# A recommender tower: waits between gathers, and the first lookup's ids spread by TensorE

**Profile.** The page is one execution under the profiler, slowest core; times in us unless marked ns, Lnnn a source line. Parts: engine busy times, 40 slices in busy tenths (PEclk is TensorE's granted clock), DMA queues, the critical chain, the costliest instruction groups (busy, mean ns, idle before and its releaser), DMA issues.

```text
span 102.1 us, 2509 instructions
## 1 busy us (share of the span) xinstructions
PE 96.7 (95%) x977; PEld 81.0 (79%) x977; DVE 72.7 (71%) x160; ACT 61.2 (60%) x147; POOL 62.1 (61%) x69
## 2 busy tenths in 40 slices
PE   5999998999999999999999999989999899998991
PEld 2345765888888888888878999979999799997981
DVE  3089999999999999999980899941536702399120
ACT  5056628597993993983516999942556533196220
POOL 5877777777777778777676767777777730000000
PEclk9999999999999999999999999999999999999999
DMA  1799598998897989999121222222222110000000
GB/s 42 165 400 398 155 316 159 356 319 207 243 303 215 268 297 145 357 381 301 48 51 51 56 53 56 53 55 51 58 51 58 51 51 0 10 0 0 6 0 1
DMA packets 6636, 14.78 MB, mean 145 GB/s; under 512 B 1824, under 2 KB 2336, under 8 KB 6624
## 3 DMA queue, kind: packets, MB, share of 16 engines
q1 hardware_dynamic: 4704, 10.68, 33.6%
q0 software_dynamic: 1920, 3.94, 13.9%
HBM read 14.61 MB, written 0.00 MB: 143 GB/s over the span
## 4 chain that ended last, share of the span: by engine, by line
PE 72%; DVE 16%; DMA 4%; issue 3%; ACT 3%; SPq 0%; DVEq 0%
PE gram_ps L580 14%; PE gram_ps L548 11%; PE gram_ps L543 9%; PE mlp_ps L606 7%; PE turn_ps L561 7%; PE mlp_ps L543 6%; PE mlp_ps L548 6%; DVE hot L500 6%; PE mlp_ps L654 6%; DVE z_sb L280 4%; DMA ids_bc<-in_ids_t_dram 4%; DVE lower_sb L507 3%; PE mlp_ps L585 3%; ACT z_sb L280 2%; DVE hot L496 2%
## 5 line engine op out<-in xcount | busy, mean ns | idle before, releaser
L401 POOL DMA_INDIRECT emb<-in_tbl_dram,ids_sb x60 | 60.7, 1012 | 20.1 <-issue 15.2
L500 DVE TENSOR_SCALAR hot<-ids_bc,row_f 125x1024 fp32r<-125x1024 int32 x43 | 30.4, 764 | 0.0
L280 DVE COPY z_sb<-gram_ps 32x128 f32<-32x128 f32 (+1 forms) x64 | 17.0, 266 | 11.0 <-PE gram_ps L580 10.1
L280 ACT COPY z_sb<-gram_ps 32x128 f32<-32x128 f32 (+1 forms) x64 | 15.6, 244 | 6.6 <-PE gram_ps L580 5.8
L543 PE MATMUL gram_ps<-hot,upper_sb 125*128 125x512 f32 x64 | 17.1, 409 | 0.0
L548 PE MATMUL gram_ps<-hot,lower_sb 125*128 125x512 f32 x64 | 16.3, 397 | 0.4 <-DVE lower_sb L507 0.4
L580 PE MATMUL gram_ps<-embT 128*64 128x56 f32 x512 | 16.3, 223 | 0.2 <-ACT embT L444 0.2
L580 PEld LDWEIGHTS gram_ps<-embT 128*64 128x64 f32 x512 | 15.5, 138 | 1.2 <-issue 0.9
L428 ACT CAST upper_sb<-tbl_sb 125x512 fp32r<-125x512 f32 (+1 forms) x22 | 12.9, 638 | 5.9 <-DMA tbl_sb<-in_hot_tables_dram 4.9
L548 PEld LDWEIGHTS gram_ps<-hot,lower_sb 125*128 125x128 f32 x64 | 11.8, 188 | 3.8 <-DVE lower_sb L507 1.4
L543 PEld LDWEIGHTS gram_ps<-hot,upper_sb 125*128 125x128 f32 x64 | 11.3, 188 | 3.3 <-DVE hot L500 0.8
(11 more groups left out here) (53 smaller groups left out, 76.0 us busy)
## 6 DMA issues: line engine op xcount, KB each, us to landing
tbl_sb<-in_hot_tables_dram SPq DMA_DIRECT2D x9, 512.0 KB, 5.8
ids_bc<-in_ids_t_dram SPq DMA_DIRECT2D x11, 256.0 KB, 4.8
emb<-in_tbl_dram,ids_sb POOLq DMA_INDIRECT x60, 4.4
w1p_sb<-in_w_pairs_dram SPq DMA_DIRECT2D x1, 768.0 KB, 8.0
tbl_sb<-in_hot_tables_dram SPq DMA_DIRECT2D x1, 640.0 KB, 6.8
tbl_sb<-in_hot_tables_dram SPq DMA_DIRECT2D x2, 256.0 KB, 4.6
w_sb<-in_W_top_dram SPq DMA_DIRECT2D x1, 512.0 KB, 10.3
bot_sb<-in_bottom_t_dram SPq DMA_DIRECT2D x1, 256.0 KB, 6.0
```

Source lines behind the costliest of these rows:

```text
L280: last = copy(dst.rearrange("p w b (k q) -> p w b k q", k=2), own)
L401: pool.indirect_dma_start(emb[:, t % 2, s, :], None, tbls[f], bass.IndirectOffsetOnAxis(ids_sb[:, t, f:f + 1], 0))\
L500: nc.vector.tensor_scalar(hot[0:OP, blocks(i, NHOT, r, 2), :], ids_bc[0:OP, a, :, :], rows[0:OP, r:r + 1], None, ALU.is_equal).then_inc(ho ...
```

**Old kernel.**

- time, median of 3: 103.8 us (103.59 to 103.9)
- profiled execution: its time, its span: 103.91 us, 102.1 us
- PE busy: 96.7 us (95%)
- DVE, ACT, POOL busy: 72.7, 61.2, 62.1 us
- chain that ended last: PE 72%, DVE 16%, DMA 4%, issue 3%, ACT 3%
- granted TensorE clock: 90% of full speed or more in all 40 slices

**Task.**

```
e = stack([tbl_0[ids[:, 0]], ..., tbl_25[ids[:, 25]]], axis=1)        # 512 x 26 x 128
all_emb = concatenate([bottom[:, None, :], e], axis=1)                # 512 x 27 x 128
gram = einsum('bfd,bgd->bfg', all_emb, all_emb)
z = gram[:, triu_i, triu_j]                                           # 351 pairs
h = concatenate([z, bottom], axis=1)                                  # 479 columns
h = maximum(h @ W_top1 + b_top1, 0)                                   # 512
h = maximum(h @ W_top2 + b_top2, 0)                                   # 256
y = h @ W_top3                                                        # 1
```

**Patch.** Two parts. More gathers wait: from the 38th of the 60 on, 20 instead of 12 name a stage of TensorE, among them single turns, and several of the stages are other ones than before. The ids of the first lookup are loaded as one row of 512 numbers on one partition; VectorE casts the row, TensorE multiplies a column of ones with it twice, which puts the ids on all partitions in two banks of PSUM. VectorE reads one bank for its first two one-hots, ScalarE copies the other to SBUF for the rest. The products of zeros are 5 before and 5 behind this, instead of 17.

```diff
--- before.py
+++ after.py
@@ -55,15 +55,18 @@
 NBT = len(BATCHES)
 
 PACE = {4 + 3 * n: ("hot", n) for n in range(1, NO + 1)}
-PACE.update({39: ("gram", 1), 41: ("gram", 2), 43: ("gram", 3), 45: ("gram", 4), 47: ("l1", 1), 49: ("l1", 2),
-             51: ("l2", 1), 53: ("gram", 5), 55: ("l1", 3), 57: ("gram", 6), 58: ("l1", 4)})
+PACE.update({37: ("turn", 10), 39: ("gram", 1), 40: ("turn", 11), 41: ("gram", 2), 42: ("gram", 3),
+             43: ("turn", 13), 45: ("gram", 4), 46: ("l1", 1), 47: ("turn", 14), 48: ("l1", 2), 49: ("turn", 15),
+             50: ("l2", 1), 51: ("gram", 5), 52: ("l3", 1), 53: ("l1", 3), 54: ("turn", 16), 55: ("gram", 6),
+             57: ("l1", 4), 58: ("turn", 17), 59: ("l2", 2)})
 NBANK = 2
 NTBL = 3
 
 NHOT = 3
 HR = 8
 NPAIR = 3
-WARM = 17
+
+WARM = (5, 5)
 
 GH = 16
 NH = Q // GH
@@ -174,6 +177,10 @@
         ids_bc = sb("ids_bc", [P, NTBL, 2, B], i32)
         hot = sb("hot", [P, (NHOT - 1) * HR + OR, B], fp32r)
 
+
+        ids_row = z_sb[0:1].rearrange("p s w b j q -> p (s w b j q)")[:, 0:B].bitcast(i32)
+        ids_row_r = hot[0:1, NHOT * HR, :]
+        one_r = sb("one_r", [1, 1], fp32r)
         turn_ps = [ps(f"turn_ps{i}", [P, TB * P]) for i in range(NBANK)]
 
         gram_ps = [ps(f"gram_ps{h}", [P, 2, B]) for h in range(NH)]
@@ -188,6 +195,8 @@
         h1_last = [mlp_ps[:, 0, 0:P], turn_ps[0][:, 0:P], turn_ps[1][:, 0:P], gram_ps[0][:, 0, 0:P]]
         h2_pair = [mlp_ps[:, 1, m * P:(m + 1) * P] for m in range(C2)]
         h2_last = [mlp_ps[:, m, 0:P] for m in range(C2)]
+
+        first_ids = {"dve": mlp_ps[:, 0], "act": mlp_ps[:, 1]}
         y_ps = mlp_ps[:, 1, 3 * P:3 * P + 1]
         y_last = turn_ps[0][:, P:P + 1]
 
@@ -197,6 +206,8 @@
         w1_in, w2_in, small_in = sem("w1_in"), sem("w2_in"), sem("small_in")
         tbl_in = [sem(f"tbl_in{i}") for i in range(NTBL)]
         first_in = sem("first_in")
+        row_in, row_cast = sem("row_in"), sem("row_cast")
+        spread, first_id = sem("spread"), sem("first_id")
         idbc_in = [sem(f"idbc_in{i}") for i in range(NTBL)]
         gathered = [[sem(f"gathered{t}_{n}") for n in range(NBT)] for t in range(T)]
         const_set = sem("const_set")
@@ -351,7 +362,10 @@
                 a = i % NTBL
                 if i >= NTBL:
                     sp.wait_ge(lower_ready, 2 * (i - NTBL + 1))
-                sp.dma_start(ids_bc[:, a, 0, :], ids_t[i:i + 1, :].to_broadcast([P, B])).then_inc(idbc_in[a], 16)
+                if i == 0:
+                    sp.dma_start(ids_row, ids_t[0:1, :]).then_inc(row_in, 16)
+                else:
+                    sp.dma_start(ids_bc[:, a, 0, :], ids_t[i:i + 1, :].to_broadcast([P, B])).then_inc(idbc_in[a], 16)
                 table = hot_tbls[:, BEFORE[i]:BEFORE[i + 1], :]
                 if i == 0:
                     load_rows(i, 0, HALF_OF[0], table, first_in)
@@ -396,8 +410,8 @@
                         f = GATHER[s]
                         if t * NG + s in PACE:
                             stage, n_done = PACE[t * NG + s]
-                            pool.wait_ge({"hot": hot_done, "gram": gram_done, "l1": l1_done, "l2": l2_done}[stage],
-                                         n_done)
+                            pool.wait_ge({"hot": hot_done, "turn": turn_done, "gram": gram_done, "l1": l1_done,
+                                          "l2": l2_done, "l3": l3_done}[stage], n_done)
                         pool.indirect_dma_start(emb[:, t % 2, s, :], None, tbls[f],
                                                 bass.IndirectOffsetOnAxis(ids_sb[:, t, f:f + 1], 0))\
                             .then_inc(gathered[t][n], 16)
@@ -407,10 +421,12 @@
             def less_one(i):
 
                 a = i % NTBL
-                act.wait_ge(idbc_in[a], 16 * (i // NTBL + 1))
+                if i > 0:
+                    act.wait_ge(idbc_in[a], 16 * (i // NTBL + (a > 0)))
                 if i >= NTBL:
                     act.wait_ge(hot_ready, BEFORE[i - NTBL + 1])
-                nc.scalar.activation(ids_bc[0:OP, a, 1, :], ids_bc[0:OP, a, 0, :], ACT.Copy, bias=-1.0)\
+                src = ids_bc[0:OP, a, 0, :] if i > 0 else first_ids["act"][0:OP]
+                nc.scalar.activation(ids_bc[0:OP, a, 1, :], src, ACT.Copy, bias=-1.0)\
                     .then_inc(less_ready, 1)
 
             def upper_part(i, halves=(0, 1)):
@@ -447,6 +463,8 @@
                     if part == len(rows) - 1:
                         last.then_inc(hot_out[k % NPAIR], 1)
 
+            act.wait_ge(spread, 2)
+            nc.scalar.copy(ids_bc[0:OP, 0, 0, :], first_ids["act"][0:OP]).then_inc(first_id, 1)
             upper_part(0, halves=(0,))
             less_one(0)
             upper_part(0, halves=(1,))
@@ -484,17 +502,28 @@
             nc.vector.memset(warm_sb[:], 0.0).then_inc(warm_ready, 1)
             dve.wait_ge(const_set, 2)
             nc.vector.tensor_copy(row_f[:], row_i[:]).then_inc(row_ready, 1)
+            dve.wait_ge(warm_ready, 1)
+            nc.vector.tensor_scalar(one_r[:], warm_sb[0:1, 0:1], 1.0, None, ALU.add).then_inc(row_cast, 1)
+            dve.wait_ge(row_in, 16)
+            nc.vector.tensor_copy(ids_row_r, ids_row).then_inc(row_cast, 1)
             dve.wait_ge(row_ready, 1)
             for i in range(NO):
                 b, a = i % 2, i % NTBL
-                dve.wait_ge(idbc_in[a], 16 * (i // NTBL + 1))
+                if i == 0:
+                    dve.wait_ge(spread, 1)
+                else:
+                    dve.wait_ge(idbc_in[a], 16 * (i // NTBL + (a > 0)))
                 if i >= NHOT:
                     dve.wait_ge(hot_done, i - NHOT + 1)
                 rows = row_f[:, int(ORS[i] == OR)]
                 single = HALF_OF[0] if i == 0 else 0
                 for r in range(single):
-                    nc.vector.tensor_scalar(hot[0:OP, block_of(i, NHOT, r), :], ids_bc[0:OP, a, 0, :],
-                                            rows[0:OP, r:r + 1], None, ALU.is_equal).then_inc(hot_ready, 1)
+
+                    if r == 2:
+                        dve.wait_ge(first_id, 1)
+                    own = first_ids["dve"][0:OP] if r < 2 else ids_bc[0:OP, a, 0, :]
+                    nc.vector.tensor_scalar(hot[0:OP, block_of(i, NHOT, r), :], own, rows[0:OP, r:r + 1],
+                                            None, ALU.is_equal).then_inc(hot_ready, 1)
                 dve.wait_ge(less_ready, i + 1)
                 for r in range(single, ORS[i], 2):
                     nc.vector.tensor_scalar(hot[0:OP, blocks(i, NHOT, r, 2), :], ids_bc[0:OP, a, :, :],
@@ -527,8 +556,17 @@
         def _(pe):
 
             pe.wait_ge(warm_ready, 1)
-            for _ in range(WARM):
-                nc.tensor.matmul(turn_ps[0][:], warm_sb[:, 0:P], warm_sb[:], start=True, stop=True)
+
+            def warm(n):
+                for _ in range(n):
+                    nc.tensor.matmul(turn_ps[0][:], warm_sb[:, 0:P], warm_sb[:], start=True, stop=True)
+
+            warm(WARM[0])
+            pe.wait_ge(row_cast, 2)
+            for who in ("dve", "act"):
+                nc.tensor.matmul(first_ids[who], one_r[:].to_broadcast([1, P]), ids_row_r, start=True, stop=True)\
+                    .then_inc(spread, 1)
+            warm(WARM[1])
 
             def hot_table(i):
```

**Effect.** The edit hardly moved the run time (-0.36%).

The changed kernel takes 103.39 us (median of 31 runs, 102.67 to 104.16) against 103.78 (31 runs, 103.2 to 104.09): ratio 0.9964, 95% interval 0.9950 to 0.9978. That is 0.4 us faster, where 0.9 was forecast. The profiled execution took 103.64 us, with a span of 101.8.

The account below looks back on a forecast made before the run. The first lookup bounds the start, then VectorE, and from 17.98 us nearly all TensorE, so the start's gain passes on almost whole: 103.8 - 0.9 (start) - 0 (waits) = 102.9 us, range 102.2 to 103.8.

Parts of the forecast that it names:

- The steps of the start: Kernel start, up to the first lookup's one-hots: one-hots 1.3 us earlier, of which 0.9 us was kept as gain.
- the first one-hot: VectorE's first one-hot, at 5.50 us before: claimed to start at about 4.2, 1.3 us earlier.
- The row: Load of the first lookup's ids as one row: issued at 1.17 us, there at about 3.2, so about 2.0 us.
- the cast: VectorE's cast of the one ids row at the start: estimated at 0.5 us.
- The products and their hand-over: TensorE's product that spreads the ids, and its hand-over, before the first one-hot: estimated at 0.5 us.
- The first table half: Table half reaching ScalarE at 6.14 us before: should land some 0.5 us earlier with 256 KB less ahead of it.
- the 0.9: Gain kept of the 1.3 us at the start, after the wait for ScalarE, an added ids copy and slower PSUM reads.
- The step that failed: New waits between the last gathers: 0 to 0.3 us of loss counted, entered as 0 in the sum.
- The slack: Last gather, landing at 84.3 us in front of its transpose at 85.94: slack of 1.6 us.
- The waits: New waits push the last gathers some 0.8 us later relative to TensorE, eating half of the slack of 1.6.
- The landing: Last gather starts at 81.8 us and lands 2.5 later; at the median landing the new waits add nothing.

**Why the prediction was half right and the size wrong.**

**What made the kernel faster is the start.** The forecast of 102.9 us took off 0.9 us for it and nothing for the new waits. In eight traces of kernels with the ids loaded as a row TensorE became the bound at 16.81 to 17.49 us, on average 17.21; in two without it at 17.98 and 18.23, on average 18.10. That is 0.9 us. With the row alone and the waits between the gathers as before, the kernel took 102.96 us in one job (ratio 0.9933, interval 0.9909 to 0.9958) and 102.95 in another (0.9904, 0.9884 to 0.9925), 0.7 to 1.0 us below the kernel before. The new waits alone changed nothing (103.88 us, ratio 1.0006, interval 0.9986 to 1.0026).

**The steps of the start: the sum nearly right, its terms not.** The forecast had the first one-hot 1.3 us earlier, at 4.2. It came at 4.35, 1.15 us earlier. The row landed faster than the assumed 2.0 us (used after 1.51) and the cast took 0.41 of an assumed 0.5. The products and their hand-over took longer, 1.25 us from the end of the cast at 3.10 to the first one-hot, where 0.5 was assumed. The first table half was there 0.97 us earlier (5.17 against 6.14) instead of 0.5. That these errors nearly cancel is luck, and so in part is the 0.9, which was a judgement and not a sum. Two one-hots that read PSUM took 746 ns each, the two from SBUF 478:

```profile
L525 DVE TENSOR_SCALAR hot<-mlp_ps,row_f 125x512 fp32r<-125x512 f32 x2 | 1.4, 746 | 1.2 <-PE mlp_ps L567 1.2
L525 DVE TENSOR_SCALAR hot<-ids_bc,row_f 125x512 fp32r<-125x512 int32 x2 | 0.9, 478 | 0.0
```

The Trainium skill, page "VectorE: DVE Perf Modes", section "Why PSUM operands drop a tier", says that VectorE has one read port for PSUM, so that an fp32 operand from there runs at the basic rate. The 746 ns beside 478 agree in direction, though the two inputs also differ in type (fp32 and int32).

What the forecast did not foresee is the next limit: the ids of the second lookup, still a broadcast. ScalarE first used them at 7.73 to 8.79 us in the eight traces. In the four where it was 8.55 or earlier, TensorE took over at 16.81 to 17.16; in the four where it was 8.65 or later, the chain of waits runs through that transfer, and TensorE took over at 17.33 to 17.49.

**The step that failed: that the new waits add nothing.** The forecast looked at the very last gather, found 1.6 us of slack between its landing and its transpose, took 0.8 of it for the waits and called the loss 0 at the median landing. All three terms were off. The slack: the batch of three gathers before the last is a little tighter, with 3.81 us from the start of its last gather (number 58 of the 60, counted from 0) to its transposes, which is 1.3 us more than a landing of 2.5. The waits: with the new waits alone and the old start, this room was 2.59 us, so they took 1.2 us and not 0.8, and left 0.1. The landing: the usual one takes 2.5 to 2.6 us, but in the profiled execution of the changed kernel it took 3.1, the room was 2.71, and TensorE stood still for 0.42 us. Its lead over the kernel before had fallen from 0.96 to 0.83 us a tile earlier in the same way (a landing of 3.4 us), and fell here to 0.38 at the last transpose. The early start did not take the room: with the old waits the gathers came earlier along with TensorE, and the room stayed at 3.59 and 3.73 us in two traces, in one of which a landing of 3.6 us went by without a wait.

That a landing behind its time is paid by the whole kernel is shown by the kernel with this one gather held back for one turn more. The room was 1.64 us, TensorE waited 0.93 us, and the kernel took 104.27 us (ratio 1.0042, interval 1.0017 to 1.0066), slower than the kernel before. From TensorE's taking over to the last instruction it was 83.33 us there and 82.72 in the profiled execution of the changed kernel, against 81.95 to 82.14 in the eight traces in which no gather holds TensorE up so.

**What stays open is the average size.** The changed kernel took 103.39 us over 31 runs (ratio 0.9964), 0.5 us more than forecast. The stall is seen in its profiled execution (103.64 us); that it is the missing 0.5 us on average is not shown, and the runs speak against it being all. In a second trace of the same kernel the room was 2.60 us, the landing 2.6, and TensorE did not wait; it then took 102.92 us (6 runs, ratio 0.9922), against 102.95 with the old waits in the same rounds. The new waits with the old start leave as little room, 2.59 us, and cost between -0.15 and 0.27 us by their interval. And without the new waits of the last ten gathers the kernel took 103.39 us with no stall in its trace. The rival is the start, which differs from one execution to the next by as much (0.68 us over the eight traces), and earlier than any wait that was changed: those begin with the 38th gather, at 53 us. The three kernels traced with TensorE taking over at 17.16 or earlier and no stall had medians of 102.92 to 102.96 us, the three at 17.33 to 17.40 had 103.16 to 103.39. That is one trace for each kernel, so it is an argument and no proof. With no named waits at all from the 39th gather on, the ratio was 0.9935, the same as with the old ones: no sign that spacing the gathers helps.

**What to carry to other kernels.**

Before a wait is called free, take for each batch the time from the start of its last transfer to its use, subtract what the wait adds, and ask that the rest hold the longest landing in the trace, not the median one. Bringing the consumer forward need not cost room: here transfers that wait for the consumer's stages came forward with it, while the new waits took 1.2 us. And before a missing half microsecond is explained from one trace, look at how far the start of the same code moves from trace to trace, and time both kernels in the same rounds.

**What the runs showed of the hardware.**

From 50 us on, when the loads of tables are over, gathers of the same size land after 2.4 to 2.6 us mostly, but some after 2.8 to 3.9. In the traces those lie beside a load of instructions, of which there were about a dozen in each execution. The last one before the gathers end came between 77.0 and 82.0 us in the ten traces, so it does not meet the same gather in each. The DMA view of the changed kernel from 80.93 to 81.9 us:

```profile
q8 instruction: 1, 0.02, 9.4%
issues: line engine op xcount, KB each, median us to landing
emb<-in_tbl_dram,ids_sb POOLq DMA_INDIRECT x1, 3.1
```

One packet of 0.02 MB took 9.4% of sixteen engines over 0.97 us, which is 1.46 us of one engine (0.094 x 16 x 0.97; the view counts a packet's whole time, also what lies behind the window). A gather with a part behind it on that engine would land late, which would fit the extra 0.3 us or more; no run moved such a load, so this is argued, not shown. The Trainium skill, page "DMA: Bandwidth & Descriptors", section "Anatomy of one DMA — SWDGE (gpsimd) path", gives a nearly constant cost of about 2.0 us for setup and completion. The usual 2.5 us, of which 0.94 is GpSimd's own work, is near it; the landings of 2.8 to 3.9 are not, and here the measured ones decide.

The second lookup's ids, 256 KB by broadcast, were used 6.0 us after their issue (2.41 to 8.43) in the changed kernel, and 5.3 to 6.4 us after it over the eight traces with the ids row, although the first broadcast ahead of them was gone. In the kernel before they had been there by 7.71 (issued at 2.58). Bytes taken out ahead of this transfer didn't bring it forward.
